# Reordering TensorE's work within a stripe and moving one gate multiply to GpSimd in a four-layer graph kernel

### What is the reference?

```python
# x (8, 2048, 64), adj (8, 2048, 2048), all float32; U (2048, 16)
def layer_0(x, W, U, w_scale):                       # W = adj
    Ws = 0.5 * (W + swapaxes(W, -1, -2))
    A = sigmoid(U @ U.T)
    K = Ws * A[None, :, :]
    deg = maximum(K.sum(axis=-1), EPS)
    d = rsqrt(deg)
    K = K * d[:, :, None] * d[:, None, :]
    return w_scale * einsum('bnm,bmc->bnc', K, x)

def layer_3(x, adj, mask, weight, bias, gamma, beta):
    y = matmul(adj, x) + x
    y = matmul(y, weight) + bias
    ...                                              # row norm, batch norm over all graphs, relu

x = layernorm(x + layer_0(x, adj, U, w_scale))
x = layernorm(x + layer_1(...))                      # three graph convolutions
x = layernorm(x + layer_2(...))
x = layernorm(x + layer_3(...))
```

### Which lines change?

In a merged stripe the two pieces of the last layer both follow unit 1, where they followed units 1 and 2, and the two K pairs both follow unit 3 for the stripe before, where pair 1 followed unit 0 of the stripe after that. The stripes of the first graph, without pieces, get the same order of K pairs. GpSimd multiplies K blocks 0, 1 and 2 by the gate and VectorE only block 3. ScalarE sums three blocks, the new one after its work on unit 3.

```diff
--- before.py
+++ after.py
@@ -565,41 +565,30 @@
                     for q in range(Q):
                         if i > 0 or q > 1:
                             unit(b, i, q)
-                        if q == 0 and i > 1:
-                            k_pair(n - 2, s, 1, first=(i == 2))
-                        elif q in (1, 2) and i + 2 < T:
-                            at_product(i + 2, q - 1)
-                        elif q == Q - 1 and i > 0:
-                            k_pair(n - 1, 1 - s, 0, first=(i == 1))
+                        for k in range(KP):
+                            if q == 1 and i + 2 < T:
+                                at_product(i + 2, k)
+                            elif q == Q - 1 and i > 0:
+                                k_pair(n - 1, 1 - s, k, first=(i == 1))
                     if i == 1:
                         pe.wait_ge(x_lo, b * 4 + OPEN)
                     if i in (1, 2):
                         add_x(i - 1)
 
-            def two_stripes(b, jj, first=False):
-
-                n = b * T + jj * 2
-                if first:
-                    k_pair(n - 2, 0, 0, first=True)
-                for s in range(2):
-                    for q in range(Q):
-                        if not (first and s == 0 and q < 2):
+            def layer_0(b):
+                for k in range(2 * Q):
+                    unit(b, k // Q, k % Q)
+                for k in range(KP):
+                    k_pair(b * T, 0, k, first=True)
+                with pe.Fori(1, TP) as jj:
+                    for s in range(2):
+                        for q in range(Q):
                             unit(b, jj * 2 + s, q)
-                        if q == 0:
-                            k_pair(n + s - 2, s, 1, first=(first and s == 0))
-                        elif q == Q - 1:
-                            k_pair(n + s - 1, 1 - s, 0)
-
-            def layer_0(b):
-                for k in range(2 * Q + 2):
-                    unit(b, k // Q, k % Q)
-                two_stripes(b, 1, first=True)
-                with pe.Fori(2, TP) as jj:
-                    two_stripes(b, jj)
+                        for k in range(KP):
+                            k_pair(b * T + jj * 2 + s - 1, 1 - s, k)
 
             def layers_0_to_2(b, with_y=False):
                 n = b * T
-                k_pair(n + T - 2, 0, 1)
                 if with_y:
                     project_halves(3, b - 1, l3ws)
                 for q in range(KP):
@@ -700,6 +689,7 @@
                         evacuate(b - 1, 3, s)
                     k_sum(b * T + i, s, 0)
                     head(b, i, 3)
+                    k_sum(b * T + i, s, 1)
                     if not (last and s == 1):
                         head(b, i + 1, 0)
                     k_sum(b * T + i, s, 2)
@@ -898,7 +888,7 @@
                 nc.vector.tensor_tensor(k, row_slot(s)[:, q * W:(q + 1) * W], turn[:, q % 2, :], ALU.add).then_inc(row_used[q], 1)
                 nc.vector.tensor_tensor(at_q(1, i, q), turn[:, q % 2, :], at_q(0, i, q), ALU.subtract)\
                   .then_inc(at_lo[q], 1)
-                if q % 2:
+                if q == Q - 1:
                     dve.wait_ge(row_used[q], n + 1 + OPEN)
                     dve.wait_ge(gated[q], n + 1 + OPEN)
                     nc.vector.scalar_tensor_tensor(k, k, 1.0, gate[:, 1, :], ALU.mult, ALU.mult,
@@ -906,9 +896,8 @@
 
             def degree(n, s):
 
-                for q in (1, 3):
-                    dve.wait_ge(k_done[q], n + 1 + OPEN)
-                dve.wait_ge(k_summed, (n + 1) * 2)
+                dve.wait_ge(k_done[Q - 1], n + 1 + OPEN)
+                dve.wait_ge(k_summed, (n + 1) * (Q - 1))
                 nc.vector.tensor_reduce(deg[:, s, 0:1], part[:, s, :], AX.X, ALU.add).then_inc(deg_sum, 1)
                 dve.wait_ge(deg_sum, n + 1)
                 nc.vector.tensor_scalar(deg[:, s, 1:2], deg[:, s, 0:1], 0.5, DEG_EPS, ALU.mult, ALU.max)\
@@ -1144,7 +1133,7 @@
                       .then_inc(y_done, 1)
 
 
-            start_at_one(dve, *row_used, *at_lo, k_done[1], k_done[3], x_lo, y_bias)
+            start_at_one(dve, *row_used, *at_lo, k_done[Q - 1], x_lo, y_bias)
             u_next(nc.vector.memset(ones[:, :], 1.0))
             u_next(nc.vector.memset(half_neg[:, :], -0.5))
             dve.wait_ge(u_in, (1 + P // R) * 16)
@@ -1290,14 +1279,14 @@
 
         @block.gpsimd
         def _(pool):
-            def k_even(n, s, q):
+            def k_gate(n, s, q):
 
                 pool.wait_ge(row_used[q], n + 1 + OPEN)
                 pool.wait_ge(gated[q], n + 1 + OPEN)
                 k = k_slot[:, s, q * W:(q + 1) * W]
-                nc.gpsimd.tensor_tensor(k, k, gate[:, 0, :], ALU.mult).then_inc(k_done[q], 1)
-
-            start_at_one(pool, k_done[0], k_done[2])
+                nc.gpsimd.tensor_tensor(k, k, gate[:, q % 2, :], ALU.mult).then_inc(k_done[q], 1)
+
+            start_at_one(pool, *k_done[:Q - 1])
             pool.wait_ge(u_step, 2)
             def scaled(b, jj, s):
 
@@ -1314,10 +1303,11 @@
             def stripe(b, jj, s, start=False):
 
                 n = b * T + jj * 2 + s
-                k_even(n, s, 0)
+                k_gate(n, s, 0)
                 if not start:
                     scaled(b, jj - 1 + s, 1 - s)
-                k_even(n, s, 2)
+                k_gate(n, s, 1)
+                k_gate(n, s, 2)
 
             def residual(b, e):
```

### What did one profiled run look like?

How to read it: one execution, slowest core, us unless ns; L and a number is a source line. 1 busy time by engine, 2 the same in 40 slices (tenths; PEclk the granted TensorE clock), 3 DMA queues, 4 the chain that set the end, 5 groups by cost and what they waited for, 6 DMA issues and landing times.

```text
span 2475.0 us, 42671 instructions
## 1 busy us (share of the span) xinstructions
PE 2164.7 (87%) x12788; PEld 997.1 (40%) x12788; DVE 1300.1 (53%) x2629; ACT 946.2 (38%) x1959; POOL 609.5 (25%) x596
## 2 busy tenths in 40 slices
PE   4899899997999989998999979998899989999810
PEld 2344344543445334453445434443344434454300
DVE  7940289323972179512992239721695128922179
ACT  5830177113751067311771137510583117711011
POOL 2510044101430034200441014400342004410055
PEclk9999999999999999999999999999999999999955
DMA  8910788019940489107980189404891069801431
GB/s 240 321 55 17 274 274 268 9 55 323 304 152 26 193 272 305 47 26 277 280 259 9 55 321 298 160 26 184 271 305 57 26 263 284 269 9 49 198 144 68
DMA packets 335719, 431.56 MB, mean 174 GB/s; under 512 B 17010, under 2 KB 280180, under 8 KB 319092
## 3 DMA queue, kind: packets, MB, share of 16 engines
q1 hardware_dynamic: 332896, 420.31, 50.4%
q10 hardware_dynamic: 2708, 9.44, 1.2%
HBM read 417.11 MB, written 12.58 MB: 174 GB/s over the span
## 4 chain that ended last, share of the span: by engine, by line
PE 69%; DMA 12%; DVE 10%; issue 5%; ACT 3%; POOL 1%; ACTq 0%; DVEq 0%; SPq 0%; POOLq 0%
PE acc L493 13%; PE side L392 9%; PE acc L455 9%; PE acc L457 9%; PE acc L456 9%; PE acc L403 7%; DMA pair<-adj 7%; PE acc L510 4%; DMA col_ring<-adj 4%; PE side L395 3%; PE side L445 2%; DVE at L899 1%; PE side L425 1%; ACT gate L685 1%; PE side L410 1%
## 5 line engine op out<-in xcount | busy, mean ns | idle before, releaser
L1298 POOL TENSOR_TENSOR pair<-pair,gate 128x512 f32<-128x512 f32 x256 | 325.9, 1273 | 741.0 <-DVE pair L898 713.5
L493 PE MATMUL acc<-at,xs 128*64 128x512 f16 x3072 | 392.7, 395 | 32.3 <-DVE xs L1007 30.2
L392 PE MATMUL side<-ident,col_ring 128*128 128x128 f32 x2048 | 338.6, 289 | 92.9 <-DVE at L899 39.2
L455 PE MATMUL acc<-at,pair 128*128 128x512 f16 (+1 forms) x1024 | 388.3, 379 | 0.0
L456 PE MATMUL acc<-at,pair 128*128 128x512 f16 (+1 forms) x1024 | 388.1, 379 | 0.0
L457 PE MATMUL acc<-at,pair 128*128 128x512 f16 (+1 forms) x1024 | 388.1, 379 | 0.0
L682 ACT ACTIVATE at<-side 128x512 f32 (+1 forms) x512 | 305.8, 597 | 197.3 <-PE side L392 170.0
L392 PEld LDWEIGHTS side<-ident,col_ring 128*128 128x128 f32 x2048 | 217.9, 142 | 385.1 <-issue 216.7
L899 DVE TENSOR_TENSOR at<-side,at 128x512 f32 (+1 forms) x512 | 350.1, 684 | 0.0
L685 ACT ACTIVATE gate<-side 128x512 f32<-128x512 f32 x512 | 304.8, 595 | 0.1
L403 PE MATMUL acc<-pair,v 128*64 128x512 f32 x1024 | 274.1, 619 | 5.6 <-POOL v L1311 5.6
(11 more groups left out here) (150 smaller groups left out, 2102.0 us busy)
## 6 DMA issues: line engine op xcount, KB each, us to landing
col_ring<-adj SPq DMA_DIRECT2D x512, 256.0 KB, 5.0
row_ring<-adj SPq DMA_DIRECT2D x128, 512.0 KB, 5.6
ht<-adj SPq DMA_DIRECT2D x128, 512.0 KB, 5.5
pair<-adj SPq DMA_DIRECT2D x64, 1024.0 KB, 7.8
row_ring<-adj SPq DMA_DIRECT2D x32, 1024.0 KB, 6.4
col_ring<-adj SPq DMA_DIRECT2D x32, 1024.0 KB, 7.0
y<-x_in SPq DMA_DIRECT2D x8, 512.0 KB, 8.2
x_all<-x ACTq DMA_DIRECT2D x8, 512.0 KB, 4.0
```

The source lines that it names most:

```text
L392: mm = nc.tensor.transpose(turn[:, q % 2, t * P:(t + 1) * P], col_ring[:, q, t, :], ident[:, :])
L455: nc.tensor.matmul(out_c, hi, at_q(0, j, c), start=start, stop=False)
L493: mm = nc.tensor.matmul(acc[g * C:(g + 1) * C, home, :], xs[:, i, part_ * C:(part_ + 1) * C], at[:, h, i, c:c + W], start=(first and n == ...
L1298: nc.gpsimd.tensor_tensor(k, k, gate[:, 0, :], ALU.mult).then_inc(k_done[q], 1)
```

### How long did it take before?

| | |
|---|---|
| time, median of 3 runs | 2475.41 us (2473.72 to 2476.32) |
| profiled execution, its own time | 2476.85 us |
| its span in the profile | 2475.0 us |
| PE busy | 2164.7 us (87%) |
| DVE busy | 1300.1 us (53%) |
| ACT busy | 946.2 us (38%) |
| POOL busy | 609.5 us (25%) |
| HBM traffic over the span | 174 GB/s |
| granted TensorE clock, mean | 0.965 |

### What was predicted before the run?

TensorE bound merged stripes at 6.76 us; after the change a 4.6 to 4.7 us chain plus 2.67 us makes some 7.3. Stripe losses of 45, 10 and 10 us were put at about +63 us: 2538 us, range 2510 to 2556.

### What happened to the run time?

The edit cost 1.8% of the run time.

The changed kernel takes 2521.18 us (median of 4 runs, 2519.28 to 2525.83) against 2475.86 us (4 runs, 2473.72 to 2476.97): a ratio of 1.0185, 95% interval 1.0162 to 1.0208. It is 45 us slower, within the predicted range and 17 us short of the predicted 2538.

The account below looks back on a forecast made before the run.

Parts of the forecast that it names:

- before the change TensorE ran back to back in the merged stripes, and nothing else bound them: Merged stripes before the change: TensorE back to back is the bound; units, K pairs and pieces make 6.76 us a stripe.
- unit 3 is held by a chain that earlier units don't shorten: Unit 0 to unit 3, over ScalarE and VectorE: keeps about 4.6 to 4.7 us though unit 1 runs earlier.
- 2.67 us from unit 3 to the next unit 0: TensorE after the chain: unit 3 at 0.80 us and K pairs at 1.01 and 0.86 add 2.67 us.
- the sum, 7.3 us a stripe and +63 us: Whole kernel: 91 merged stripes with pieces give 45 us, 14 without 10, 14 first-batch 10; about +63 us, 2.5%.
- the way to the other side: VectorE, freed of a multiply, ends unit 3's wait: 0.25 us saved in some 100 stripes, about 2450 us; faster: chance 0.07.

### Why was the prediction right, and where its sum was off?

**The main cause.** A stripe is four units on TensorE, 0 to 3, with two pieces of the last layer and two K pairs between them; in the first graph it has no pieces, and where it has them it is called merged. The kernel is 45 us slower because both K pairs now stand between unit 3 and the next unit 0. With nothing but that moved, the kernel before takes 2522.3 us, the changed one 2521.2, and a merged stripe takes 7.20 us in both, against 6.76 before. Before, 4.95 us of TensorE's work lay from unit 0 to unit 3, more than the 4.56 us after which ScalarE and VectorE have freed unit 3's bank, and 1.81 us from there to the next unit 0. Moving a K pair from before unit 3 to behind it can't bring unit 3 earlier than those 4.56 us, and it makes the rest 2.64 us: 7.20 in place of 6.76, though TensorE has less work.

**Step: before the change TensorE ran back to back in the merged stripes, and nothing else bound them.** Right. From 340 to 408 us, some ten such stripes, TensorE's transposes waited 0.4 us in all. Giving GpSimd a third of the gate multiplies from VectorE and ScalarE a third sum, with TensorE's order left alone, changed nothing that can be measured (ratio 1.0002, 0.9980 to 1.0024).

**Step: unit 3 is held by a chain that earlier units don't shorten.** Right. The chain runs from unit 0 over ScalarE's copy, VectorE's addition and subtraction, ScalarE's sum and VectorE's degree to the addition and subtraction of unit 1. The prediction gave it 4.6 to 4.7 us and it takes 4.56 in the merged stripes, with unit 3 idle 0.82 us for VectorE's subtraction. With the sum and the degree moved out of it, unit 3 came after 4.17 us in a stripe that no transfer disturbed (median 4.22), and the transposes' waits for VectorE fell from 147.9 to 100.1 us. That kernel took 2511.8 us, no clear gain, for the waits for column blocks grew from 5.0 to 33.1 us.

**Step: 2.67 us from unit 3 to the next unit 0.** Right; it is 2.64: 0.77 for the unit and 1.87 for both K pairs. Grouping does save a drain of some 0.15 us, and two units in a row start only 0.71 us apart, not 0.80. TensorE pays these savings out as waiting.

**Step: the sum, 7.3 us a stripe and +63 us.** The direction and the term were right, the size was not. Its terms, 45 for the merged stripes with pieces, 10 for those without and 10 for the first graph, add up to 65. A merged stripe takes 7.20 us, 0.1 less than forecast, because the chain takes 4.56 us where 4.6 to 4.7 were put, from 4.73 in the first graph. The stripes cost 54.5 us more: 40.9 in those with pieces, 3.2 in those without, counted to the last copy of each graph, and 10.4 in the first graph. Between the stripes the kernel gained 10.0 us that the prediction had no term for and no run explains. That leaves 44.5, and with 2.0 us less ahead of the first stripe and behind the last one the 42.5 us between the two profiled spans; the medians differ by 45. Without the 10 us the forecast would have been closer, so they didn't help it.

**Step: the way to the other side.** It was that VectorE, freed of a multiply, would let unit 3 go early. It did not come about. The multiply of K block 1 had come behind the subtraction that releases unit 3, so its going couldn't help: 4.56 us from unit 0 to unit 3 with GpSimd's third block and without it.

**What the prediction didn't see** is that the two pieces together cost too. With the K pairs put back, the changed kernel still takes 2496.6 us against 2474.9 with the pieces apart, because unit 2 then comes late and the next unit 0 can't start until unit 2's bank is free, 2.91 us after unit 2. With both groupings this is hidden: the next unit 0 is late anyway, and 2521 us with the pieces together and 2522 with them apart are the same.

The Trainium skill, "Perfetto Trace Analysis", section "Optimizing Tensor Performance", says that independent matmul groups should rotate through different PSUM banks, so that one group's evacuation overlaps the next group's matmuls. These runs agree, and here the order decides how far the overlap holds: with two banks, a unit that waited for its bank mostly started 2.8 to 2.9 us after the unit two before it (2.87 us from unit 0 to unit 2 in the changed kernel, 2.91 from unit 2 to the next unit 0 with the K pairs put back; the shortest distance in the changed kernel's trace is 2.66), and what TensorE has to do beyond that delays the next fill.

### What carries over to other kernels?

Where two banks alternate, work put between the fills costs nothing up to the time that a bank takes to come back, and delays the next fill beyond it. Spreading the fillers one to a gap was the fastest of the orders tried here: grouping the two K pairs saved a drain of 0.15 us and cost 0.44 us a stripe. Find the longest chain from one fill to a later one before moving anything behind that later one: whatever stands after it is added to the chain in full. Here an engine with slack took work over at no cost, and it brought nothing either, so test such a part alone before crediting it.

### What did the runs show of the hardware beyond that?

The granted TensorE clock fell to half its full level inside the first graph's stripes, between 59 and 63 us and again between 103 and 108, where before the change it was at the full level from 40 us to the end of these stripes. Windows of the kernel after (columns: length, then busy us and instructions of PE, PEld, DVE, ACT and POOL, granted clock, DMA share, GB/s) and the K pairs that run through the second window shown:

```profile
50.00:55.00 5.00, 4.07 (x23) 2.00 (x24) 4.62 (x11) 4.22 (x10) 4.10 (x5) 1.00 1.06 298
...
60.00:65.00 5.00, 4.66 (x18) 1.52 (x14) 2.29 (x5) 2.40 (x7) 1.25 (x2) 0.70 0.79 260
```

```profile
59.61 3.59 PE L403 MATMUL acc<-pair,v 128*64 128x512 f32 x8
```

The eight matmuls took 3.59 us at 1.2 GHz where they take 1.94 at 2.4, and that stripe 8.78 us. In the same stripe TensorE had waited 1.14 us for unit 2 and 0.86 for unit 3. It happened in two of the 16 stripes of that graph, about 3 us in all; stripes with the same waits ran at the full clock too, so what brings it on stays open. It isn't what made the kernel slower: over the stripes of all graphs the clock stood at the half level for 14.2 us before the change and for 11.8 after it.

VectorE's additions and GpSimd's gate multiplies did not slow each other. In the kernel after, 374 of VectorE's 512 additions lay over a multiply of GpSimd for more than 0.3 us, and took 686 ns like those that didn't; an addition has one input in PSUM and one in SBUF.

VectorE's own gate multiply has both inputs in SBUF, and it did collide with GpSimd's scaling of `v` (L1311), which reads SBUF too. From the trace before the change:

```profile
330.57 0.68 DVE L904 SCALAR_TENSOR_TENSOR pair<-pair,gate 128x512 f32<-128x512 f32 x1
330.60 0.80 POOL L1311 TENSOR_TENSOR v<-y,d 128x64 f32 x1 [0.19 <-POOL d L1307]
...
405.44 0.29 POOL L1311 TENSOR_TENSOR v<-y,d 128x64 f32 x1 [0.18 <-POOL d L1307]
405.71 0.68 DVE L904 SCALAR_TENSOR_TENSOR pair<-pair,gate 128x512 f32<-128x512 f32 x1
```

Undisturbed, the scaling takes 0.29 us. In the 18 of 128 cases where it began after VectorE's multiply, it took 0.41 to 0.83 us and ended 0.15 us after the multiply's end each time, however far into the multiply it had begun. The Trainium skill, "SBUF — State Buffer", section "Summary: rules for kernel authors", says that the second to issue fully blocks when VectorE has two SBUF inputs while GpSimd reads SBUF. The trace agrees. With the K pairs alone moved the other side waited too: in 105 cases the scaling came first, and the multiply took 728 ns on the mean, up to 780, in place of 682. In the changed kernel the two never overlapped, and with GpSimd's third block alone they didn't either, at no change in time, so these collisions cost the kernel nothing that can be measured.
